# A transformer block in one kernel: the filter matrix laid out by the host, a shorter first preparation, and a new order of steps behind the scan

**Profiler page.** The page is one execution under the profiler, slowest core; times in us unless marked ns, Lnnn a source line. Parts: engine busy times, 40 slices in busy tenths (PEclk is TensorE's granted clock), DMA queues, the critical chain, the costliest instruction groups (busy, mean ns, idle before and its releaser), DMA issues.

```text
span 455.5 us, 14202 instructions
## 1 busy us (share of the span) xinstructions
PE 347.0 (76%) x6328; PEld 256.8 (56%) x6328; DVE 271.0 (60%) x610; ACT 149.0 (33%) x259; POOL 100.1 (22%) x178
## 2 busy tenths in 40 slices
PE   0986884685285797789798868896887979278996
PEld 0443753664224466566576556565775847266885
DVE  3768612037648459573576695749548667567554
ACT  1441632111243261225333513273152345024221
POOL 5282254011451251420020514201200000200000
PEclk9998896557588869798899998899699999788999
DMA  7898214002311001120000011200000000000000
GB/s 242 156 94 201 39 13 118 4 4 43 90 12 26 3 3 20 21 35 1 1 3 2 27 26 14 35 2 3 1 26 3 4 0 0 1 0 23 2 1 23
DMA packets 46956, 15.07 MB, mean 33 GB/s; under 512 B 39600, under 2 KB 45872, under 8 KB 46640
## 3 DMA queue, kind: packets, MB, share of 16 engines
q1 hardware_dynamic: 43744, 12.07, 15.6%
q10 hardware_dynamic: 3152, 2.10, 1.5%
HBM read 9.71 MB, written 5.49 MB: 33 GB/s over the span
## 4 chain that ended last, share of the span: by engine, by line
PE 41%; DVE 25%; POOL 11%; issue 9%; DMA 8%; ACT 4%; SPq 1%; DVEq 0%; ACTq 0%
PE ps L545 14%; PE ps L442 9%; PE ps L584 9%; DVE x L1172 3%; POOL rn L364 2%; POOL prod L385 2%; DMA x_sb<-in_x 2%; POOL g L397 2%; PE ps L613 2%; PE ps L483 2%; DVE v_room L1161 2%; DMA a_it<-a_d 2%; POOL t_it L387 2%; DMA a_d<-a_hc 2%; DMA t<-t_d 1%
## 5 line engine op out<-in xcount | busy, mean ns | idle before, releaser
L1161 DVE TENSOR_TENSOR v_room<-toep_room,ps 128x512 f32<-128x512 f32 x64 | 43.7, 684 | 39.9 <-PE ps L545 20.2
L584 PE MATMUL ps<-w_sb,v_room 128*128 128x128 f32 x512 | 64.7, 281 | 3.1 <-issue 2.2
L584 PEld LDWEIGHTS ps<-w_sb,v_room 128*128 128x128 f32 x512 | 62.9, 196 | 6.3 <-DVE v_room L1161 3.2
L830 ACT ACTIVATE toep_room<-ps 128x512 f32<-128x512 f32 x64 | 38.2, 597 | 81.7 <-PE ps L545 79.1
L545 PE MATMUL ps<-x_hi,w_sb 128*128 128x512 f32 x128 | 62.9, 492 | 2.5 <-ACT toep_room L830 1.4
L545 PE MATMUL ps<-x_lo,w_sb 128*128 128x512 f32 x128 | 53.3, 416 | 0.0
L545 PE MATMUL ps<-x_hi,w_lo 128*128 128x512 f32 x128 | 53.2, 415 | 0.0
L1172 DVE SCALAR_TENSOR_TENSOR x<-ps,rs,x 128x128 f32<-128x128 f32 x128 | 36.0, 343 | 28.4 <-PE ps L584 28.3
L397 POOL TENSOR_TENSOR g<-gm,mh 128x16 f32<-128x16 f32 x4 | 12.8, 3188 | 139.0 <-DVE gm L1273 139.0
L545 PEld LDWEIGHTS ps<-x_hi,w_sb 128*128 128x128 f32 x128 | 26.4, 206 | 12.2 <-ACT toep_room L830 3.2
L442 PE MATMUL ps<-v_hc,toep_room 32*32 32x64 f32 x768 | 25.0, 285 | 6.0 <-issue 4.0
(11 more groups left out here) (195 smaller groups left out, 600.9 us busy)
## 6 DMA issues: line engine op xcount, KB each, us to landing
shear_d<-toep_room SPq DMA_DIRECT2D x1, 1536.0 KB, 12.4
toep_room<-shear_d SPq DMA_DIRECT2D x4, 384.0 KB, 6.4
a_d<-a_hc SPq DMA_DIRECT2D x4, 256.0 KB, 3.2
t<-t_d SPq DMA_DIRECT2D x4, 256.0 KB, 3.3
v_room<-in_w SPq DMA_DIRECT2D x1, 1024.0 KB, 7.5
v_room<-in_w ACTq DMA_DIRECT2D x1, 1024.0 KB, 9.4
out_y<-x ACTq DMA_DIRECT2D x4, 256.0 KB, 2.3
shear_d<-in_flr SPq DMA_DIRECT2D x1, 1008.0 KB, 15.6
```

What stands on the lines that cost most here:

```text
L584: ins = pe.matmul(yb[:, P * j:P * j + P], fu[:, e % 2, f, P * j:P * j + P], w2_sb[:, FC * e + f, :], start=(f == 0), stop=(f == FC - 1))
L830: act.activation(sg[:, i % 2, :], ps[GATE[bank_of(p, i)]][:, :], ACT.Silu).then_inc(s["sg_ready"], 1)
L1161: dve.tensor_tensor(fu[:, e % 2, f, :], sg[:, i % 2, :], ps[VALUE[bank_of(p, i)]][:, :], ALU.mult).then_inc(s["fu_ready"], 1)
```

**Old kernel.**

- median of 3 runs: 457.14 us (452.65 to 457.82)
- the profiled execution, its own time: 457.45 us
- its span: 455.5 us
- TensorE busy: 347.0 us, 76%
- VectorE busy: 271.0 us, 60%
- ScalarE busy: 149.0 us, 33%
- GpSimd busy: 100.1 us, 22%
- granted TensorE clock, 0 to 40 us, 75 to 100 us, 200 to 300 us: 1.00, 0.50, 0.93
- k projection of all four pairs on TensorE (32 matmul records): 19.8 us

**Task.**

```python
def attn(x):                                    # x: layer-normed, H = 4 heads of 32
    q, k, v = silu(short_conv(x @ W.T, taps))   # 4 taps each
    beta = sigmoid(x @ Wb.T)
    q, k = l2norm(q), l2norm(k)
    # per chunk of 32 tokens: A = -tril(kb @ k.T, -1); T = inverse(I - A)
    u, w = T @ (v * beta), T @ (k * beta)
    # scan over 8 chunks: u_i = u - w @ S; o = q @ S + tril(q @ k.T) @ u_i; S = S + k.T @ u_i
    short, long = fir(v, 3 taps), fir(v, 63 taps)
    paths = (short, long, delta, v)
    hmid = gelu([x, mean and variance of each path] @ gate_w1.T + gate_b1)
    probs = softmax((hmid @ gate_w2.T + bias) / temp); probs = max(probs, floor); probs /= sum
    return rmsnorm(sum(probs[i] * paths[i])) * onorm_w @ Wo.T

def ffn(x):
    scores = softmax(x @ Wg); top 2, renormalised
    return sum over experts of score * ((silu(x @ W11[e]) * (x @ W12[e])) @ W2[e])

x = x + attn(layernorm(x))
x = x + ffn(layernorm(x))
```

**Change tried.** The Toeplitz matrix is laid out by the host and comes in by one transfer. TensorE runs 18 matmuls on a tile of ones while it waits for the input. GpSimd builds its constants between the two powers of the layer norm; the power of the q and k norms is taken in two parts, k first. The inverse of pair 0 runs on VectorE, and the later values of the short filter come behind the masks. Twenty filter channels lie ahead of the loop instead of 16, and the q and k projections of pair 1 are in the first pass instead of ahead of it. In the lists, six FFN halves (10 to 15) are held for the next pass instead of four, TAIL has a new order, and ScalarE runs one tiny Gelu and one tiny exponential ahead of the real ones.

```diff
--- before.py
+++ after.py
@@ -31,7 +31,9 @@
 
 A1_VEC, A2_VEC, MIX_VEC, A1_POOL, B_VEC = 6, 22, 5, 28, 16
 
-PADS_READY, ALL_CONSTS = 7, 33
+ONES_READY, PADS_READY, ALL_CONSTS = 1, 7, 33
+WARM = 18
+FIR_FIRST = 20
 
 
 
@@ -52,14 +54,17 @@
     return [("y", e), ("add", e)]
 
 
-START = [("conv", 0), ("t16t", 0), ("mix0", 1), ("t16", 0), ("y_out", 0), ("dgate", 12), ("dsig", 12),
-         ("dvalue", 12), ("mix1", 1), ("dfuse", 12), ("dy", 5), ("mix2", 1), ("mix_sq", 1), ("dadd", 5), ("conv", 1),
-         ("k_silu", 0), ("t32", 0), ("scale0", 1), ("vb", 0), ("t32_add", 0), ("moved", 0), ("dgate", 13),
-         ("dsig", 13), ("dvalue", 13), ("dfuse", 13), ("w", 0), ("w_out", 0), ("k_hc", 0), ("conv", 2), ("scale1", 1),
-         ("out", 1), ("dgate", 14), ("dsig", 14), ("dvalue", 14)]
-SCAN = [[("ln_cen", 1), ("ln_sq", 1), ("dy", 6), ("dfuse", 14), ("dgate", 15), ("dsig", 15), ("ln_var", 1),
-         ("dadd", 6), ("conv", 3)],
-        [("dvalue", 15), ("ln_out", 1), ("dfuse", 15)], [("x2t", 1), ("dy", 7), ("dadd", 7)],
+def dgv(i):
+    return [(what, i) for what in ("dgate", "dsig", "dvalue")]
+
+
+START = [("t16t", 0), ("conv", 0), ("mix0", 1), ("t16", 0), ("y_out", 0), *dgv(10), ("mix1", 1), ("dfuse", 10),
+         ("k_silu", 0), ("conv", 1), *dgv(11), ("mix2", 1), ("mix_sq", 1), ("dy", 4), ("dfuse", 11), ("scale0", 1),
+         ("t32", 0), ("t32_add", 0), ("vb", 0), ("moved", 0), ("dadd", 4), *dgv(12), ("w", 0), ("w_out", 0),
+         ("k_hc", 0), ("dy", 5), ("dfuse", 12), ("scale1", 1), ("conv", 2), *dgv(13), ("dadd", 5), ("out", 1),
+         ("dfuse", 13)]
+SCAN = [[("ln_cen", 1), ("ln_sq", 1), ("dy", 6), *dgv(14), ("dadd", 6), ("ln_var", 1), ("conv", 3)],
+        [("dfuse", 14), *dgv(15), ("ln_out", 1), ("dfuse", 15)], [("x2t", 1), ("dy", 7), ("dadd", 7)],
         [("q_silu", 0), ("q_hc", 0), ("qk_sq", 0), ("norms", 0)],
         [("router", 1), ("beta", 0), ("tanh", 0), ("beta_hc", 0), ("dstore", 0)],
         [("gate", 0), ("sig", 0), ("value", 0), ("fuse", 0)],
@@ -68,18 +73,14 @@
         [("sig", 3), ("value", 3), ("fuse", 3), ("centre", 0), ("square", 0)],
         [("y", 0), ("add", 0), ("centre", 3), ("spread", 0)], [("gate", 4), ("sig", 4), ("value", 4), ("fuse", 4)],
         [("gate", 5), ("square", 3), ("sig", 5), ("value", 5), ("spread", 3)], [("fuse", 5)],
-        [("gate", 6), ("y", 1), ("add", 1), ("sig", 6), ("value", 6), ("centre", 1), ("square", 1)]]
-TAIL = [("fuse", 6), ("delta", 0), ("gate", 7), ("sig", 7), ("value", 7), ("centre", 2), ("spread", 1), ("fuse", 7),
-        ("square", 2), ("y", 2), ("add", 2), ("hidden_x", 0), ("spread", 2), ("stats", 0), ("gate", 8), ("sig", 8),
-        ("value", 8), ("fuse", 8), ("hidden_s", 0), ("gate", 9), ("sig", 9), ("value", 9), ("fuse", 9), ("gelu", 0),
-        ("y", 3), ("add", 3), ("logits", 0), ("gate", 10), ("sig", 10), ("value", 10), ("exp_in", 0), ("fuse", 10),
-        ("y", 4), ("exp", 0), ("add", 4), ("gate", 11), ("sig", 11), ("value", 11), ("softmax", 0), ("fuse", 11)]
-
-rest = [("fir", channel) for channel in range(DH // 2, DH)]
-for what, count in (("t16", 2), ("t32", 2), ("w", 2)):
-    at = START.index((what, 0)) + 1
-    START[at:at] = rest[:count]
-    del rest[:count]
+        [("gate", 6), ("centre", 1), ("sig", 6), ("value", 6), ("square", 1)]]
+TAIL = [("delta", 0), ("fuse", 6), ("centre", 2), ("spread", 1), ("square", 2), ("y", 1), ("gate", 7), ("sig", 7),
+        ("value", 7), ("hidden_x", 0), ("spread", 2), ("fuse", 7), ("stats", 0), ("gate", 8), ("sig", 8),
+        ("gelu_set", 0), ("hidden_s", 0), ("add", 1), ("value", 8), ("y", 2), ("gelu", 0), ("exp_set", 0), ("fuse", 8),
+        ("logits", 0), ("add", 2), ("y", 3), ("gate", 9), ("exp_in", 0), ("exp", 0), ("sig", 9), ("value", 9),
+        ("softmax", 0), ("fuse", 9), ("add", 3)]
+
+rest = [("fir", channel) for channel in range(FIR_FIRST, DH)]
 for items in SCAN[:-1]:
     if rest and not any(what == "g" for what, _ in items):
         items.append(rest.pop(0))
@@ -88,9 +89,10 @@
 SCAN[9].append(("reload", 0))
 SCAN[12].append(("split", 1))
 
-LAST_TAIL = TAIL + [("mix0", 0), ("gate", 12), ("sig", 12), ("value", 12), ("mix1", 0), ("fuse", 12), ("y", 5),
-                    ("mix2", 0), ("mix_sq", 0), ("add", 5), ("gate", 13), ("sig", 13), ("value", 13), ("scale0", 0),
-                    ("fuse", 13), ("scale1", 0)]
+LAST_TAIL = TAIL + [("mix0", 0), ("gate", 10), ("sig", 10), ("value", 10), ("mix1", 0), ("fuse", 10), ("gate", 11),
+                    ("sig", 11), ("value", 11), ("mix2", 0), ("mix_sq", 0), ("y", 4), ("fuse", 11), ("gate", 12),
+                    ("sig", 12), ("value", 12), ("scale0", 0), ("add", 4), ("fuse", 12), ("y", 5), ("gate", 13),
+                    ("sig", 13), ("value", 13), ("add", 5), ("scale1", 0), ("fuse", 13)]
 ALONE = [("out", 1), ("dgate", 14), ("dsig", 14), ("dvalue", 14), ("ln_cen", 1), ("ln_sq", 1), ("dy", 6),
          ("dfuse", 14), ("dgate", 15), ("dsig", 15), ("dvalue", 15), ("ln_var", 1), ("dadd", 6), ("dfuse", 15),
          ("ln_out", 1), ("x2t", 1), ("dy", 7), ("dadd", 7), ("dstore", 0), ("router", 1), ("weigh", 0), *gv(0, 1, 2, 3)]
@@ -99,7 +101,7 @@
 PATHS = (0, 3, 1, 2)
 
 
-def build(nc, x, early, taps_row, late, flr, w11, w12, w2, out):
+def build(nc, x, early, taps_row, late, toep_in, w11, w12, w2, out):
     ctx = ExitStack()
     with ctx:
         def sb(name, *shape):
@@ -137,7 +139,7 @@
         w11_sb, w12_sb = sb("w11_sb", E, FF), sb("w12_sb", E, FF)
         w11_lo, w12_lo = sb("w11_lo", E, FF), sb("w12_lo", E, FF)
         w2_sb = sb("w2_sb", E * FC, D)
-        temp = sb("temp", 4)
+        temp, table_out = sb("temp", 4), sb("table_out", 2 * NPAIR)
 
         ones, ident = sb("ones", P), sb("ident", P)
         neg_low = sb("neg_low", DH)
@@ -205,11 +207,10 @@
         FIR = (2, 3, 5, 6)
 
 
-        shear_d = nc.dram_tensor("shear_d", [C, D, LAGS * C], F32).ap()
         a_d = nc.dram_tensor("a_d", [M, P, C], F32).ap()
         t_d = nc.dram_tensor("t_d", [M, P, C], F32).ap()
 
-        names = """early_loaded late_loaded expert_loaded x_first_loaded x_rest_loaded zeros_ready consts_ready pool_consts shear_stored
+        names = """early_loaded late_loaded expert_loaded x_first_loaded x_rest_loaded zeros_ready consts_ready pool_consts
         toep_loaded t_zeroed w_scaled
         xn_ready xt_done xt_copied v_proj v_silu v_ready short_first short_ready ln_cen ln_sq ln_ms ln_rs
         fir_done long_ready temp_act temp_vec stats_zero
@@ -219,7 +220,7 @@
         p_copied delta_ready cen_ready psq_ready stats_ready hmid_done hm_ready lg_done ex_in ex_out mix_ready
         osq_ready om_ready orn_ready mix_vec ot_ready wo_done x1_ready
         b_cen b_sq b_ms b_rs xn2_ready x2t_done x2t_ready x2_split w_split raw_loaded r_done r_in r_ex gate_done val_done sg_ready fu_ready
-        y2_done acc_done out_stored v_vec a1_vec a2_vec b_vec a1_pool""".split()
+        y2_done acc_done out_stored v_vec a1_vec a2_vec b_vec a1_pool a1_dve""".split()
         s = {n: sem(n) for n in names}
         u_ready = [sem(f"u_ready{n}") for n in range(NC)]
         s_ready = [sem(f"s_ready{n}") for n in range(NC - 1)]
@@ -270,19 +271,9 @@
             sp.dma_start(late_sb[:, :], late).then_inc(s["late_loaded"], 16)
             sp.dma_start(x_sb[:, NT:2 * B, :], x_d[:, NT:2 * B, :]).then_inc(s["x_rest_loaded"], 16)
 
-            sp.wait_ge(s["zeros_ready"], 1)
-            sp.dma_start(shear_d.rearrange("s (g c) k -> (s g) (c k)", g=4), toep_room[:, :]).then_inc(s["shear_stored"], 16)
-            sp.wait_ge(s["shear_stored"], 16)
-            sheared = bass.AP(shear_d.tensor, 0, [[D * LAGS * C + 1, C], [LAGS * C, D], [1, KL]])
-            sp.dma_start(sheared, flr.partition_broadcast(C)).then_inc(s["shear_stored"], 16)
-            sp.wait_ge(s["zeros_ready"], 2)
-            sp.dma_start(t_d.rearrange("m p j -> p m j"), t16[:, :, :]).then_inc(s["t_zeroed"], 16)
-            sp.wait_ge(s["shear_stored"], 32)
-            for h in range(H):
-                sp.dma_start(toep[C * h:C * h + C, :, :], shear_d[:, C * h:C * h + C, :]).then_inc(s["toep_loaded"], 16)
+            sp.dma_start(toep_room[:, :], toep_in).then_inc(s["toep_loaded"], 16)
             sp.wait_ge(s["ln_ms"], 2)
             sp.dma_start(w2_sb[:], w2.rearrange("e (c p) d -> p (e c) d", p=P)).then_inc(s["expert_loaded"], 16)
-            sp.wait_ge(s["t_zeroed"], 16)
 
             def first(u):
 
@@ -293,6 +284,11 @@
                 for k in range(2):
                     sp.dma_start(a_it[64 * k:64 * k + 64, :, :],
                                  blocks[k, :, :, HB * k:HB * k + HB]).then_inc(s["a_items"], 16)
+
+                if u == 0:
+                    sp.wait_ge(s["zeros_ready"], 1)
+                    sp.dma_start(t_d.rearrange("m p j -> p m j"), t16[:, :, :]).then_inc(s["t_zeroed"], 16)
+                    sp.wait_ge(s["t_zeroed"], 16)
 
                 sp.wait_ge(s["t_items"], u + 1)
```

(96 more changed lines are left out.)

**Outcome.** The kernel now needs 6.3% less time.

The changed kernel took 426.96 us (median of 4 runs, 424.62 to 429.69) against 456.28 us before: ratio 0.937, 95% interval 0.929 to 0.945.

A forecast was written before the change was run, and what follows sets the result against it. The prediction took the chain of pair 0's inverse to end the preparation, and waits to bound the stretch behind each scan and the last tail. Sum: 457 - 5 - 7 - 5 = 440 us, range 428 to 451.

The forecast's parts named there:

- preparation and first pass: Preparation and first loop pass together: much of the 10 us gained ahead of the loop goes back, net gain 5 us.
- behind the scan: Stretch behind each scan: preloaded tables and looser order give 2 to 3 us in each of three passes, 7 in sum.
- last tail: Last tail: TensorE waits 8.0 us for o_t; two more held halves of about 2.5 us each fill 5 of it.
- Preparation: Ahead of the loop: masks 5 to 6 us earlier, pair 0's inverse 4 us shorter, loop start about 62 instead of 71.65 us.
- The first pass: First loop pass: pair 1's projection adds about 8 us, four filter channels leaving save about 3 us.
- The other side: First pass stretched by 10 us plus 5, longer stretch ahead of each scan costing 3 us in two passes: 468 us; slower, 0.03.

**Why the prediction was right in its direction and wrong in its size.**

The prediction was 440 us, as 457 less 5 (preparation and first pass), 7 (behind the scan) and 5 (last tail). The kernel took 427.0 us against 456.3. In the two profiled executions, 455.5 and 424.4 us long, the same stages lost 12.4 us up to the masks of pair 1 (VectorE's masking of its scores, from which the next pass's inverse starts; 10.5 in the preparation, 1.9 in the first pass), 1.3 us from there until the first FFN input, 13.9 us in the two middle passes, and 3.6 us behind them.

**The main causes.** Three things made the gain. The preparation reached the loop 10.5 us earlier. Six filter channels left the start of the loop, where TensorE was the limit: moving channels alone on the kernel before took the time from 454.8 to 448.6 us. And the two middle passes took 159.6 instead of 173.5 us, of which 8.3 us were TensorE's busy time for the same 2688 matmul records, at a mean granted clock of 0.95 instead of 0.89.

**Preparation: right in sum.** It said that the loop would start at about 62 us because GpSimd's constants stood ahead of the norm's power, and that the inverse on VectorE would save 4 us. The loop started at 61.1 us, and the inverse took 7.0 instead of 10.3 us. The masks ahead of it came 8.3 us earlier (38.34 instead of 46.63 us), where 5 to 6 were forecast, and the inverse began 7.0 us earlier, behind values of the short filter on VectorE. No run took the parts of the preparation apart.

**The first pass: the step that failed first.** The prediction held that much of the 10 us would go back: 8 us more for the projection of pair 1, 3 us less for four filter channels, so a first pass that grows by 5. It shrank by 1.9 us. Both terms were off. I count here from TensorE's first matmul of the loop to the masks.

The projection was charged in full and cost 2.4 to 2.9 us. Twelve of its 16 matmul records do stand in the chain of waits of the pass, with 8.0 us (pieces of 2.74, 3.32 and 1.98); the other four ran in the wait ahead of the loop. But the stretch took 33.8 us without it, in the kernel before with only the filter channels moved, and 36.7 us in the changed kernel. With the projection alone put back ahead of the loop, the changed kernel took 34.3 us for the stretch, started it 2.3 us later, and ended at 428.4 us. Around the projection other things shrank: at the start of the pass the pieces in which TensorE waited for nothing that the profile shows fell from 4.9 us to 2.5 us, and the granted clock of the pass was 0.81 with the projection inside and 0.65 and 0.66 without. How much each of the two gave back wasn't separated.

The filter channels saved 4.8 us (38.5 to 33.8), not 3. Six left the stretch up to the masks, at about 0.8 us each. The chain of the kernel before fits a saving in full: between 71.65 and 95.80 us it has nothing but TensorE's own matmuls and such pieces ("issue"), and no copy by another engine.

```profile
73.83 2.79 issue
76.62 2.54 PE ps L442 x109
79.16 1.11 issue
80.27 2.59 PE ps L442 x117
```

So the term of 5 us came out at 10.5 + 4.8 - 2.9 = 12.4 us. What the "issue" pieces are stays open.

**Behind the scan: the largest miss, and for a wrong reason.** The prediction gave 2 to 3 us a pass, 7 in sum, for the preloaded tables and the looser order; the middle passes gained 7 us each. The preload showed no gain: without it the kernel took 424.9 us. In the kernel before the Gelu load ran at the last moment, right behind a silu and ahead of a Gelu whose input was there (chain of waits):

```profile
208.95 0.03 ACT toep_room L830
208.98 0.59 issue
209.57 1.28 ACT L856
210.85 0.01 issue
210.86 1.27 ACT hm L856 x2
```

In the new order the last silu ahead of the load ends before TensorE's result is there (the Gelu then waits 0.72 us for it, 0.87 us without the preload), so the load is out of the chain with or without the preload. The 1.28 us agree with the 1283 ns that the Trainium skill gives for a load in "ScalarE: Activation LUTs", section "What ACT_TABLE_LOAD costs".

What the sum had no term for is TensorE's clock. In the kernel before TensorE waited 3.2 us in the scan, and the work behind ran at a granted clock of 0.50, the lower level (1.2 GHz). Timeline, the FFN matmuls behind such a wait, before and then after (start, us, what):

```profile
184.27 0.50 PE L442 MATMUL ps<-vb,t_t 32*32 32x32 f32 x6 [3.21 <-ACT s_sb L946]
...
185.66 0.63 PE L545 MATMUL ps<-x_hi,w_lo 128*128 128x512 f32 x1
186.09 0.63 PE L545 MATMUL ps<-x_lo,w_sb 128*128 128x512 f32 x1
```

```profile
170.97 0.23 PE L441 MATMUL ps<-vb,t_t 32*32 32x32 f32 x5 [2.26 <-ACT s_sb L953]
...
171.69 0.39 PE L546 MATMUL ps<-x_hi,w_lo 128*128 128x512 f32 x1
171.93 0.40 PE L546 MATMUL ps<-x_lo,w_sb 128*128 128x512 f32 x1
```

They start 0.43 us apart before and 0.24 us apart after, where the wait ahead was 2.3 us and the granted clock stayed at 1.00, the upper level (2.4 GHz). The Trainium skill, "TensorE: Matmul & The Clock Gate", section "What's actually happening", says that "the default state is throttled, and activity releases the throttle"; these two stretches agree. A difference of this kind stands in the chain of waits too: the four matmuls of the hidden layer, behind a wait for VectorE, took 3.60 us before (at 204.61 us, granted clock 0.5 to 0.6) and 1.98 us after (at 185.35 us, 1.00). The wait ahead of these was 2.3 us in the kernel before, as short as the one that left the clock alone above, so the length of the last wait doesn't decide it by itself.

How the gain divides was tested in parts. With the new preparation and the old lists (442.1 us) the middle passes were 7.5 us shorter at a clock of 0.94, and their idle time was that of before. With the new lists and the old preparation (445.3 us) they were 5.8 us shorter, 4.2 of it busy time at 0.93. With four held halves instead of six the kernel took 433.9 us, so holding two more is worth 7 us and the new order about 8 of the 15 us between 442.1 and 427.0.

The busy time and the higher clock are measured; that the clock made the gain is argued, and the record speaks on both sides. With the order held, time and clock do go together: of 20 further executions of the kernel before, the shortest had a span of 448.4 us at a clock of 0.884, the longest 459.3 us at 0.859. But with the projection put back in the changed kernel, which leaves the lists of the middle passes alone, they took 159.1 us with 2.6 us more busy time at a clock of 0.93 and 3.1 us less waiting: there the lower clock made them no longer. Why the new preparation raised the clock 100 us later, in passes whose lists it leaves alone, stays open. The split power, the one part of it that I see acting there, was tried alone on the kernel before: 454.8 us, no gain. Its traced middle passes took 171.0 us at 0.91, so some 2.5 of the 7.5 us may be no more than the spread between executions.

**Last tail: right in kind, too large.** The prediction said that two more halves would fill 5 of the 8.0 us that TensorE waited for o_t. That wait fell to 1.2 us, but VectorE's sums and products were then waited for instead (3.6 and 2.6 us at the longest), and all behind the middle passes is 3.6 us shorter.

**The other side: not seen.** The way to a slower kernel was a first pass that grows by more than the preparation gained; it shrank by 1.9 us, projection included.

**What to carry to other kernels.**

Price a step by what limits the stretch in which it stands, and check the price by taking it out. At the loop's start TensorE was itself the limit, so six filter channels taken from there saved 4.8 us, their full length; ahead of the loop, where TensorE waited for a transfer, four more left its start where it was. A length in the chain of waits isn't the price either: the projection stood there with 8.0 us and cost 2.4 to 2.9 us. Count the steps that change their place, not only those that leave. And compare two kernels from a mark that other changed work doesn't delay. Before a preload is credited, look in the timeline whether the load's activation already waits for its input. And for a stage in which the busiest engine is TensorE, read the granted clock beside the busy time: filling waits there may pay twice, as less waiting and as shorter matmuls, though here the second part isn't shown by itself.

**What the runs showed that I had not expected.**

Removing a piece from the chain of waits gave nothing: GpSimd's power of 5.44 us was in the chain of a middle pass, and cutting it in two left the time at a ratio of 1.000 (0.995 to 1.005), and queued FFN work stood in the chain in its place.

The 18 matmuls on ones (36 records) did not make the first projection faster. TensorE's timeline, before and then after:

```profile
12.09 6.00 PE L483 MATMUL ps<-xnp,wkc 128*128 128x512 f32 x8 [0.69 <-ACT xnp L753]
17.93 3.60 PE L483 MATMUL ps<-xnp,wqc 128*128 128x512 f32 x8
```

```profile
1.04 7.01 PE L457 MATMUL ps<-ones 128*128 128x128 f32 x36 [1.04 <-POOL ones L321]
...
11.63 6.36 PE L485 MATMUL ps<-xnp,wkc 128*128 128x512 f32 x8 [0.69 <-DVE wbe L1002]
```

The k projection took 6.0 us before and 6.4 us after, the q projection of the same size behind it 3.6 us in both. The matmuls on ones had ended at 8.05 us, and TensorE was mostly idle until 11.63 us. The granted clock of before reads 1.00 from 12 to 16 us although the same eight matmuls were as slow as after, where it reads 0.50: at the start of this trace the durations tell more than the granted clock does.
